# Contexts divided and packed in the attention phase, rows routed by one-hot products, expert tiles fetched and added back by index

## The diff under test

- Attention phase: after each window SP spreads the sums over 128 partitions, POOL raises them to -1, SP stores and reloads them as rows, POOL multiplies, and SP stores 64 packed rows. The queries and keys of even units lie in the place of W2 of experts 0 to 3. W2 of experts 4 to 7 is loaded at the phase's start, of 0 to 3 before the last unit. The zeroing of the slots in DRAM is gone.
- Routing phase: unpadded contexts and Wo, unrolled chunks, normalised rows stored to DRAM, the choice taken chunk by chunk, and only the two best logits weighted. 64 pairs of one-hot tiles are made by DVE and ACT and multiplied by TensorE into lists of token, target and weight for each slot.
- Scatter phase: gone. Expert phase: POOL fetches the rows of a tile by an indirect DMA and adds the weighted results to x_mid in DRAM by an indirect DMA; DVE weights the result in an operation of its own. SP loads the outer residual once.
- Combining phase: a plain norm of x_mid and the residual; the normalising moves to ACT.

```diff
+class Contexts:
+    def store(self, sp, w):
+        sp.wait_ge(self.copied, w + 1)
+        for h in range(4):
+            sp.dma_start(self.inv[32 * h:32 * h + 32, :], self.csb[32 * h + DH:32 * h + DH + 1, :]).then_inc(
+                self.sums_spread, 16)
+        sp.wait_ge(self.inverse, w + 1)
+        sp.dma_start(self.scr["inv"].rearrange("h (p t) -> (h p) t", p=32), self.inv[:]).then_inc(self.inv_stored, 16)
+        sp.wait_ge(self.inv_stored, 16 * w + 16)
+        for h in range(4):
+            sp.dma_start(self.inv_rows[32 * h:32 * h + DH, :], self.scr["inv"][h].partition_broadcast(DH)).then_inc(
+                self.inv_loaded, 16)
+        sp.wait_ge(self.divided, w + 1)
+        for h in range(4):
+            sp.dma_start(self.scr["ctx"][w, DH * h:DH * h + DH, :], self.csb[32 * h:32 * h + DH, :]).then_inc(
+                self.stored, 16)
+    def divide(self, pool, w):
+        pool.wait_ge(self.sums_spread, 64 * w + 64)
+        pool.tensor_tensor(self.inv[:], self.inv[:], self.mone[:], ALU.pow).then_inc(self.inverse, 1)
+        pool.wait_ge(self.inv_loaded, 64 * w + 64)
+        pool.tensor_tensor(self.csb[:], self.csb[:], self.inv_rows[:], ALU.mult).then_inc(self.divided, 1)
...
 attention_phase, SP, unit(u):
+                    else:
+                        sp.wait_ge(S("pv"), 4 * KT * u)
+                        beside.load_w2(sp, range(4))
                     for qc in range(3):
+                        if 4 * u + qc > 0:
+                            out.store(sp, 4 * u + qc - 1)
                         neg_max(4 * u + qc + 1)
+                    out.store(sp, 4 * u + 2)
...
 route_phase, VectorE:
-                def scale(c, b):
-                    v.wait_ge(S(f"ctx{b}"), 80 * c + 80)
-                    v.tensor_tensor(cx[b][:], cx[b][:], rbc[b][:], ALU.mult).then_inc(S("scaled"), 1)
...
+                for r in range(PIECES):
+                    if r >= 2:
+                        v.wait_ge(S("slots"), r - 1)
+                    for i in range(PIECE):
+                        k, n = divmod(PIECE * r + i, N)
+                        v.tensor_scalar(at_tile[r % 2][:, i, 0:NT], tile_at[:], start[:, k, n:n + 1],
+                                        after_id[:, n:n + 1], ALU.is_equal, ALU.mult)
+                        ins = v.tensor_scalar(at_place[r % 2][:, i, :], iota[:], place[:, k, n:n + 1], None,
+                                              ALU.is_equal)
+                    ins.then_inc(S("one_hot"), 1)
...
 expert_phase:
-                def load(j):
-                    wait(sp, S("x_turned"), j)
-                    sp.dma_start(xs[:], xin[j]).then_inc(S("x_slots"), 16)
...
+                def fetch(j):
+                    wait(pool, S("x_turned"), j)
+                    pool.indirect_dma_start(xs[:], None, scr["xn"], bass.IndirectOffsetOnAxis(
+                        ap=token[:, j:j + 1], axis=0)).then_inc(S("x_slots"), 16)
+                def spread(j):
+                    pool.wait_ge(S("y"), j + 1)
+                    pool.indirect_dma_start(scr["x_mid"], bass.IndirectOffsetOnAxis(ap=target[:, j:j + 1], axis=0),
+                                            y[j % 2][:], None, compute_op=ALU.add).then_inc(S("y_added"), 16)
...
-                with pool.Fori(0, NT) as j:
-                    pool.wait_ge(S("y"), j + 1)
-                    pool.dma_start(yout[j], y[:]).then_inc(S("y_stored"), 16)
+                fetch(1)
+                for j in range(NT):
+                    if j + 2 < NT:
+                        fetch(j + 2)
+                    if j > 0:
+                        pool.wait_ge(S("y_added"), 16 * j)
+                        pool.nop().then_inc(S("y_free"), 1)
+                    spread(j)
...
                 def out(j, par):
                     e = expert(v, j)
-                    wait(v, S("y_stored"), 16 * j)
+                    v.tensor_copy(part[par][:], at(share, j))
                     v.wait_ge(S("down"), j + 1)
-                    v.tensor_tensor(y[:], psD[par][:, 0:C], b2[:, e, :], ALU.add).then_inc(S("y"), 1)
+                    v.tensor_tensor(y0[par][:], psD[par][:, 0:C], b2[:, e, :], ALU.add)
+                    v.drain()
+                    v.wait_ge(S("y_free"), j + 1)
+                    v.tensor_scalar(y[par][:], y0[par][:], part[par][:], None, ALU.mult).then_inc(S("y"), 1)
```

More of the change, by code:

```diff
@@ L1103, in neg_max @@
                     pool.tensor_tensor(nmp[:, 2], nmr[:], nmp[:, 1], ALU.subtract).then_inc(S("neg_max_parts"), 1)
[L1105 to L1109, removed]
-                neg_max(0)
[L1112 to L1115, removed]
+                neg_max(0)
+                neg_max(1)
+                for w in range(NWIN - 1):
+                    out.divide(pool, w)
+                    if w + 2 < NWIN:
+                        neg_max(w + 2)
 E_ = 8
@@ L1122, with route_phase @@
 NT = 2 * N + E_ - 1
-def route_phase(nc, w, vec, scr, xn, slot, wts, eid):
+def route_phase(nc, w, pre, scr, contexts, route):
     with ExitStack() as ctx:
@@ L1148, in route_phase @@
         mhalf = sb("minus_half", [P, NQ])
[L1149 to L1158, removed]
+        iota_i = sb("iota_i", [P, P], I32)
+        iota = sb("iota", [P, P])
+        tile_at = sb("tile_at", [P, NT])
+        part_i = sb("part_i", [P, N], I32)
+        after_id = sb("after_id", [P, N])
+        per_id = sb("per_id", [P, N])
+        spare = sb("spare", [P, 1])
+        cx = [sb(f"ctx{b}", [P, CH, QW]) for b in range(2)]
+        xm = [sb(f"x_mid{b}", [P, NQ, C]) for b in range(3)]
+        st = sb("stats", [P, NQ, 6])
+        mv = [sb(f"mean_var{b}", [P, NQ, 2]) for b in range(2)]
+        rs = [sb(f"rstd{b}", [P, NQ]) for b in range(2)]
+        n_tile = [sb(f"n_tile{b}", [P, NQ, C]) for b in range(2)]
         mT = sb("mT", [P, CH, W])
@@ L1179, in route_phase @@
[L1179 to L1186, removed]
@@ L1187, in route_phase @@
-        hin = scr["h1"].rearrange("b (c q p) d -> b c p q d", q=NQ, p=P)
-        xout = scr["x_mid"].rearrange("b (c q p) d -> b c p q d", q=NQ, p=P)
-        NC = T // W
+        off = sb("first", [P, E_])
+        gap = sb("gap", [P, N])
+        wts = sb("weights", [P, 2, N])
+        sf = sb("slot_f", [P, 2, N])
+        place = sb("place", [P, 2, N])
+        start = sb("tile_start", [P, 2, N])
+        ROUND = 1.5 * 2 ** 23 * P
+        tot, cum, tmp = (sb(n, [P, N, E_]) for n in ("tot", "cum", "tmp"))
@@ new lines, in route_phase @@
+        tl = sb("tiles", [P, E_, N])
+        ee = sb("ends", [P, NT, E_ - 1])
+        ef, row, aside = (sb(n, [P, NT]) for n in ("expert_f", "token_f", "target_f"))
+        PIECE = 8
+        PIECES = 2 * N // PIECE
+        at_place = [t.rearrange("p k t -> p (k t)").rearrange("p (i t) -> p i t", t=P) for t in cx]
+        at_tile = [sb(f"at_tile{b}", [P, PIECE, 2 * NT]) for b in range(2)]
+        ps = ctx.enter_context(nc.psum_tensor("r_ps", [P, 8, 512], F32))
+        tok = [ps[:, 2 * b:2 * b + 2, :].rearrange("p a (q c) -> p (a q) c", c=C) for b in range(2)]
@@ new lines, in route_phase @@
+        psl = [ps[:, 6 + b, 0:NQ * E_].rearrange("p (n e) -> p n e", e=E_) for b in range(2)]
+        psc = ps[:, 0, 0:2 * N * E_].rearrange("p (k n e) -> p k n e", k=2, e=E_)
+        slots = ps[:, 1, 0:2 * NT]
+        K = B * T // W
+        cin = scr["ctx"].rearrange("(b g c) r t -> b c g r t", b=B, g=GROUPS)
+        hin = scr["h1"].rearrange("b (c q p) d -> (b c) p q d", q=NQ, p=P)
+        xout = scr["x_mid"][0:B * T].rearrange("(k q p) d -> k p q d", q=NQ, p=P)
+        nout = scr["xn"].rearrange("(k q p) d -> k p q d", q=NQ, p=P)
@@ L1213, in _ @@
[L1213 to L1232, removed]
+                def load_ctx(k, groups):
+                    for g in groups:
+                        r = 64 * (g % 2)
+                        sp.dma_start(cx[k % 2][r:r + 64, g // 2, :], cin[k // 4, k % 4, g]).then_inc(
+                            S(f"ctx{k % 2}"), 16)
+                def load_h1(k):
+                    sp.dma_start(xm[k % 3][:], hin[k]).then_inc(S(f"h1{k % 3}"), 16)
@@ new lines, in _ @@
+                load_ctx(0, range(GROUPS))
+                sp.dma_start(wo[:], w["Wo"].rearrange("(k p) n -> p k n", p=P)).then_inc(S("weights"), 16)
+                load_h1(0)
+                contexts.store(sp, NWIN - 1)
+                sp.dma_start(wg[:], w["Wg"].rearrange("(k p) n -> p k n", p=P)).then_inc(S("weights"), 16)
+                load_ctx(1, range(GROUPS))
+                load_h1(1)
+                load_h1(2)
+                sp.dma_start(scr["x_mid"][B * T:B * T + P], pre.zero[:]).then_inc(S("spare_rows"), 16)
@@ new lines, in _ @@
+                for k in range(K):
+                    if k + 2 < K:
+                        sp.wait_ge(S("x_mid"), k + 1)
+                        if k + 2 == K - 1:
+                            sp.wait_ge(contexts.stored, 64 * NWIN)
+                        load_ctx(k + 2, range(GROUPS))
+                    sp.wait_ge(S("x_mid"), k + 1)
```

(158 more changed lines are left out.)

406 lines of the change are left out of this document (177 added, 229 removed).

## What the kernel has to compute

```python
x = L0_attn_x                                   # (2, 2048, 256) f32
x = x + _layernorm(rwkv_block(_layernorm(x)))   # the first block, not touched here
x = x + _layernorm(ffn_block(_layernorm(x)))

def ffn_block(x):                               # D = 256, H = 16, E = 8 experts, F = 1024, K = 2
    h = _layernorm(x, ln1_g, ln1_b)
    q, k, v = (h @ W for W in (Wq, Wk, Wv))     # in 16 heads of 16
    attn = softmax(einsum('bhqd,bkhd->bhqk', q, k) / sqrt(16))
    ctx = einsum('bhqk,bkhd->bqhd', attn, v).reshape(B, S, D)
    x = x + ctx @ Wo
    m = _layernorm(x, ln2_g, ln2_b)
    probs = softmax(m @ Wg)
    wts, idx = top_k(probs, 2)
    wts = wts / sum(wts)
    h1 = gelu(einsum('td,edf->etf', m, W1) + b1)
    ye = einsum('etf,efd->etd', h1, W2) + b2
    return x + sum_k(wts[k] * ye[idx[k], token])
```

## The kernel as it stood

| what | value |
|---|---|
| median of 3 runs | 2888.84 us (2886.16 to 2888.94) |
| profiled execution | 2885.61 us, span 2884.0 us |
| PE, DVE, ACT, POOL busy | 84%, 66%, 59%, 15% |
| DMA moved | 188.04 MB |

### Profiler output for the unedited kernel

One profiled execution on the slowest core, in us unless ns is written; L12 is line 12 of the kernel. 1 busy time (PEld: TensorE's weight loads), 2 busy tenths in 40 slices (PEclk: granted clock), 3 DMA queues, 4 the chain that ended last, 5 costly groups with the idle time before them and its releaser, 6 DMA issues. The chain is left out here.

```text
span 2884.0 us, 52910 instructions
## 1 busy us (share of the span) xinstructions
PE 2418.1 (84%) x20034; PEld 1261.4 (44%) x20035; DVE 1890.5 (66%) x2468; ACT 1704.1 (59%) x3356; POOL 433.1 (15%) x520
## 2 busy tenths in 40 slices
PE   4699999727999999999999999995840799999930
PEld 2456666401222222222222222221640799999930
DVE  6688886328999999999999999980450222222226
ACT  4477775204888888888888888885110333333310
POOL 1122232130000000000000000000007111111146
PEclk8899999857999999999999999998865899999975
DMA  2022232287031030404022030003735111111136
GB/s 88 8 77 70 70 96 68 66 207 201 9 53 23 17 56 13 64 6 67 9 43 30 20 56 13 20 6 84 210 94 207 37 36 36 36 36 36 35 108 195
DMA packets 151643, 188.04 MB, mean 65 GB/s; under 512 B 14400, under 2 KB 121920, under 8 KB 151328
## 3 DMA queue, kind: packets, MB, share of 16 engines
q1 hardware_dynamic: 139344, 150.97, 20.9%
q0 software_dynamic: 12112, 34.49, 3.5%
HBM read 111.61 MB, written 73.40 MB: 64 GB/s over the span
## 5 line engine op out<-in xcount | busy, mean ns | idle before, releaser
L1058 DVE TENSOR_REDUCE part_max<-ps_scores 128x2 f32<-128x1024 f32 x1024 | 1205.7, 1221 | 145.2 <-PE ps_scores L966 117.7
L1042 ACT ACTIVATE probs<-ps_scores_t 128x512 f32<-128x512 f32 x2048 | 1106.6, 596 | 194.2 <-PE ps_scores_t L983 133.7
L983 PE MATMUL ps_scores_t<-q_stack,k_stack 99*32 99x512 bf16 (+1 forms) x8192 | 637.6, 384 | 13.6 <-DMA q_stack<-neg_max_rows 6.7
L996 PE MATMUL ps_ctx<-probs,v_tiles 128*32 128x512 f32 x4096 | 535.2, 596 | 8.4 <-ACT probs L1042 7.3
L966 PE MATMUL ps_scores<-k_stack,q_stack 64*128 64x512 bf16 x2048 | 379.4, 395 | 65.0 <-DMA q_stack<-scr_parts 44.0
L983 PEld LDWEIGHTS ps_scores_t<-q_stack,k_stack 99*32 99x32 bf16 (+1 forms) x8192 | 188.4, 96 | 470.8 <-ACT probs L1042 287.4
L1574 ACT ACTIVATE xn<-e_xt,expert_vec 128x128 f32<-128x128 f32 x142 | 57.3, 453 | 417.5 <-PE e_xt L1526 417.5
L1536 PEld LDWEIGHTS e_up<-xn 128*128 128x128 f32 x2272 | 266.3, 193 | 6.1 <-DVE xn L1609 1.4
L1536 PE MATMUL e_up<-xn 128*128 128x128 f32 x2272 | 266.9, 276 | 2.0 <-ACT xn L1574 2.0
L966 PEld LDWEIGHTS ps_scores<-k_stack,q_stack 64*128 64x128 bf16 x2048 | 95.5, 93 | 393.8 <-issue 228.2
L1548 PE MATMUL e_down<-expert_w,xn 128*128 x1136 | 256.8, 379 | 0.0
(11 more groups left out here) (201 smaller groups left out, 2112.7 us busy)
## 6 DMA issues: line engine op xcount, KB each, us to landing
expert_w<-in_W SPq DMA_DIRECT2D x16, 1024.0 KB, 14.1
scr_parts<-qk_parts SPq DMA_DIRECT2D x16, 768.0 KB, 6.5
k_stack<-scr_parts SPq DMA_DIRECT2D x96, 128.0 KB, 10.3
q_stack<-scr_parts SPq DMA_DIRECT2D x96, 128.0 KB, 10.8
scr_x_slots<-expert_zero_row SPq DMA_DIRECT2D x1, 9088.0 KB, 38.7
xn<-scr_x_slots SPq DMA_DIRECT2D x71, 128.0 KB, 2.0
scr_y_slots<-xn POOLq DMA_DIRECT2D x71, 128.0 KB, 2.9
scr_v_aug<-v_aug SPq DMA_DIRECT2D x16, 512.0 KB, 3.6
```

The costliest lines, as they stand in the source:

```text
L983: ins = pe.matmul(psS[c:c + COLS, n % 3, :], kst[all_rows(h), par, h, kt * P + c:kt * P + c + COLS], qst[all_rows(h), par, h, QW * qc:QW * ...
L996: ins = pe.matmul(psC[32 * h:32 * h + 32, :], vt[:, kt, 32 * h:32 * h + 32], pb[kt % 2][:, h, :], start=(kt == 0), stop=(kt == KT - 1))
L1042: act.activation(pb[kt % 2][:, h, :], psS[:, ring(w, kt, h) % 3, :], ACT.Exp, scale=DH ** -0.5).then_inc(S("ring_read"), 1)
L1058: v.tensor_reduce(pmx[:, 2 * p:2 * p + 2, a, c], psM[:, n % 2], AX.X, ALU.max).then_inc(S("max_read"), 1)
```

## Timing with the edit

The edit cost 9.8% of the run time.

The changed kernel took 3170.23 us (median of 4 runs, 3166.41 to 3174.66) against 2887.82 us; the ratio is 1.098 (95% interval 1.096 to 1.099). The profiled execution has a span of 3168.0 us against 2884.0 us, 284 us more.

What follows compares the result with a forecast made beforehand. Attention was taken as bound by TensorE and hardly touched, with everything decided after it. 2889 us less 180 for three shrinking stretches plus 170 for expert-tile stalls gave 2879; predicted 2875 us, range 2800 to 2960.

Steps and rivals of the forecast that it cites:

- The stall: Expert phase: the fetch, issued behind the result's write, makes TensorE wait 1.7 to 3 us a tile; 170 us more taken.
- with the transposes and the down product, 4.0 us: Expert phase: 4.0 us of other work added to the rows' landing at 5.3 to 6.6 us, giving 9.3 to 10.6 a tile.
- The attention phase ... I price it at zero: Attention phase: bound by TensorE and hardly touched by the change, so priced at zero.
- What shrank: Three stretches after attention: routing about 35 us less, scatters with their phase 85, combining phase 58; sum 180 us.
- half of 112.9 us less 27: Routing phase: packed, divided contexts halve 68.1 us busy and 44.8 waiting, against 27 us of one-hot pieces; net about 35 less.
- the scatters: Scatter phase: 64 scatters of rows, 61.6 us busy and 19.2 us of issue, go with their phase; 85 us less.
- 8 MB at 200 GB/s: Combining phase: 108 us of gathers become a load, norm and store of 8 MB, about 50 us; 58 us less.
- The one-hot pieces: Routing phase: 64 one-hot pieces, estimated at 0.4 us of VectorE each, add 27 us.
- The rival named for slower: Expert phase: fetch queues behind adding write, VectorE's weight copy holds back GpSimd's issue; 10.9 us a tile, about 2970; slower 0.43.

## Afterwards

### Why the prediction was wrong

**The main cause of the 282 us.** GpSimd issued the fetch of the next expert tile behind the write of a result, and that write waits for the down product. TensorE therefore stood idle for some 3 us in each of 71 tiles, and then ran most of the down product at the lower clock. The expert stretch grew from 520 to 936 us. With the fetch moved ahead of the write and nothing else, the kernel took 2751.3 us: 419 us less, and 4.7% faster than before the change.

**The stall was foreseen and roughly sized.** The forecast had the fetched rows landing 5.3 to 6.6 us after the end of a down product, which made TensorE wait 1.7 to 3 us a tile. The trace shows the transposes starting 6.5 us after it on average (6.4 to 7.0 in most tiles), a wait of 2.8 us: inside the range, near its upper end. What was too short is the write's issue: 1.92 us on average, where 0.96 us had been taken from plain indirect writes. In 68 tiles VectorE's copy of expert weights ran beside the write, and the write ended 0.1 us after the copy, 1.8 to 2.2 us after its own start. In the last three tiles, with no copy beside them, it took 1.55 to 1.59 us; a plain write took 0.97 to 0.99 there, and 1.85 beside the copy. The Trainium skill, DMA: Bandwidth & Descriptors, section SWDGE vs HWDGE vs iDMA, says that GpSimd writes its descriptors into state from which VectorE's two-port mode locks it out; the trace agrees so far as these durations go, and no run here shows in which mode the copy ran.

**The step that failed: "with the transposes and the down product, 4.0 us".** The forecast added 4.0 us of other work to the time at which the rows land, to get the length of a tile. That took the tile's other work at the price of the trace before, where TensorE never idled between tiles and the granted clock was 0.99. After a stall the transposes took 0.64 us and the down product 5.9 us on average, 6.5 us together. The wait as it was measured, with 4.0 us of work behind it, would have given 10.5 us a tile, inside the forecast of 9.3 to 10.6; with 6.5 us of work the tile took 13.3. The mean clock of the stretch was 0.78: TensorE went to and fro between 2.4 GHz, at which the up products still ran, and 1.2 GHz. With twelve products whose result nobody uses in each stall, the rows arrived no earlier, but the clock was 0.99, the down product took 3.7 us and the kernel 3015.6 us, 155 us less. So of the 419 us about 155 are the clock and 264 the waiting. (TensorE was busy for 202 us longer. Of these, 180 are the transposes and the down products; some 22 are overlap between products, lost where TensorE waits in between. The twelve products took 170 of the 180 us away, but TensorE then stood 15 us longer before the down products.) The Trainium skill, Perfetto Trace Analysis, section Matmul Optimizations, says that TensorE "dynamically scales power based on utilization" and that matmuls should run back to back; the run with the filled stall agrees.

**"The attention phase ... I price it at zero" was wrong by 42 us.** The forecast called the phase bound by TensorE and hardly touched. Its busy times changed little: those of ScalarE and VectorE by under 1 us, that of TensorE from 1250 to 1263 us. But the first windows of six units grew by 48 us in sum, partly offset by a first window that ended 4.9 us earlier. Small DMAs of the division (of contexts by their sums) wait behind the 3 MB of the next unit's queries and keys for up to 16.8 us, and GpSimd, which waits for them in order, prepares the next maxima late; TensorE idles, and starts again at a granted clock of 0.61. In the last unit, where 4 MB of W2 went ahead but moved some 2.7 times as fast, the division ended before the maxima were due and the window kept its 40.7 us. With the whole store of the contexts put ahead of the loads the six windows took 16 us less and the kernel 11 us less, which its runs do not tell from noise; with only the sums ahead, and the fetch ahead of the write, the kernel took 14 us less than with the fetch edit alone. Both moved the cost to other small DMAs and did not remove it. How to get back the rest stays open.

**What shrank: the sum was right, in part by luck.** Forecast 180 us, measured 175: 103 us from attention to the experts (forecast 120) and 72 in the last phase (forecast 58). The two errors, 17 and 14 us, nearly cancel. The forecast's own terms do not quite give its figures either: half of 112.9 us less 27 is 29 us and not 35, the scatters have 81 us in the rows and not 85, and 8 MB at 200 GB/s is 40 us and not 50. The last phase moved them at 240 GB/s in 35 us. The one-hot pieces followed each other on VectorE every 0.42 us, as estimated, but VectorE also waited for TensorE between batches (6.6 us in sum), and the first projection waited 21.8 us for a small load that SyncE issued only after the last contexts' division.

**The rival named for slower was half right.** It had the fetch queue behind the adding write and VectorE's copy of expert weights hold back GpSimd's issue, at 10.9 us a tile and 2970 us. The copy does hold back the issue, by 0.9 us for a plain write and 0.3 to 0.6 for an adding one. The fetch does not queue behind the adding write in any way that counts: with a plain write its median landing stayed at 2.8 us. The clock, which made the tile 13.3 us long, is in neither the forecast nor the rival.

### What to carry to other kernels

When one engine issues both the input of the next step and the output of this one, write the order down and ask what the input then waits for; an input issued behind an output has lost all the slack that its own engine gave it. Issue whatever depends only on free buffers first. And price work behind a new stall of TensorE at the lower clock: here a hole of 3 us in a tile of 13 cost 2.3 us more in the next product.

Here small DMAs behind 3 MB on one queue landed after up to 16.8 us, where 1.7 us is the median; behind 4 MB that moved faster it was 6.7 us. Such DMAs do not belong behind a long backlog, least of all when an engine with other duties waits for them in program order, and the backlog is to be counted in time and not in bytes.

### What the runs showed of the hardware that was not expected

Idle gaps of about 3 us, one in each tile, were enough to bring the mean granted clock from 0.99 to 0.78, and filling them with discarded products gained 155 us. With a plain write instead of an adding one the waits were 13 us shorter in sum and the down products 41 us. In that run waits of 2.6 to 2.7 us were followed by down products of 3.7 us in some tiles and of 6.5 in others, so the length of the wait just before does not settle the clock.

With VectorE quiet, an indirect write that adds took 1.55 to 1.59 us to issue and a plain one 0.97 to 0.99. Beside a VectorE copy of 128x2048 elements that began 0.5 us after it, either took 1.85 us and ended 0.1 us after the copy. A power of 128x16 elements on GpSimd took 2.91 us, where one of 128x4 took 1.01.
